# Three of five source one-hots per slot moved from VectorE to ScalarE in the spline stage of a four-layer graph network

### Which function is being tuned?

```python
bu = tent_basis(edge_attr[:, 0], 4)
bv = tent_basis(edge_attr[:, 1], 4)
basis = (bu[:, :, None] * bv[:, None, :]).reshape(-1, 16)
xj = x[edge_index[1]]                      # dst of the edge
msg = basis[:, 0:1] * (xj @ w2[0])
for k in range(1, 16):
    msg = msg + basis[:, k:k + 1] * (xj @ w2[k])
out = segment_sum(msg, edge_index[0])      # summed by src
x = layernorm(x + out)
```

### What was edited?

In each slot VectorE makes the one-hots of columns 0 and 1; the one of column 1 now stands after the sum of the corners. ScalarE makes those of columns 2 to 4, a slot ahead: a Square of (code - node) for each column, then one Relu of (1 - square) over all three in place. It gets its own copy of the codes and two semaphores, and TensorE waits for both makers. The rounding constant goes from 2^23 to 3 * 2^22, and a table of three identity blocks that nothing reads is dropped.

```diff
@@ -120,6 +120,7 @@
     LS = 5
     SLOTS = L // LS
     BLOCKS = J // LS
+    NEAR = 2
 
     PE_COLS = {"gat": 12, "cheb0": 14, "cheb1": 14, "gatv2": 14, "agnn": 14}
     PE_MOST = max(PE_COLS.values())
...
-    ROUND = float(1 << 23)
+    ROUND = float(3 << 22)
...
+        far_codes = sb("far_codes", [NP, SLOTS, LS])
...
-        stack3 = sb("stack3", [3 * D, D])
...
+        far_squared = sem("far_squared")
+        far_hots_made = sem("far_hots_made")
@@ -833,6 +836,7 @@
                     def turn_of(begin, end):
                         for c in range(SLOTS):
                             pe.wait_ge(slot_picked, picked_n.up())
+                            pe.wait_ge(far_hots_made, picked_n.at())
                             for t in range(LS):
                                 for lot in range(LOTS):
                                     ins = pe.matmul(ps[0:NP, lot, 0:PICKS * 3 * D], lot_hots[c][:, t, lot, :],
@@ -1134,18 +1138,54 @@
                         ins.then_inc(group_copied, 1)
                 slots_n = Count()
 
-                def high_parts():
+                hots_n = Count()
+
+                def far_codes_of(t0):
+
+                    nc.scalar.activation(far_codes[:, :, :].rearrange("p s t -> p (s t)"), src_f[:, bass.ds(t0, L)],
+                                         ACT.Copy).then_inc(far_squared, 1)
+                    squared.up()
+
+                def far_hots(c, reused=True):
+
+                    hots_n.up()
+                    if reused:
+                        act.wait_ge(slot_summed, hots_n.at(-SLOTS))
+                    act.wait_ge(far_squared, squared.at())
+                    for t in range(NEAR, LS):
+                        ins = nc.scalar.activation(lot_hots[c][:, t, :, :].rearrange("p l c -> p (l c)"),
+                                                   nodes16[:, 0:LOTS * NP], ACT.Square,
+                                                   bias=far_codes[:, c, t:t + 1], scale=-1.0)
+                    ins.then_inc(far_squared, 1)
+                    act.wait_ge(far_squared, squared.up())
+                    far = lot_hots[c][:, NEAR:LS, :, :].rearrange("p t l c -> p (t l c)")
+                    nc.scalar.activation(far, far, ACT.Relu, bias=1.0, scale=-1.0).then_inc(far_hots_made, 1)
+
+                def high_parts(t_next, reused=True):
 
                     for c in range(SLOTS):
                         act.wait_ge(slot_used, slots_n.up())
                         nc.scalar.activation(parts[:, c, :, 0:D], prod[:, c * LS:(c + 1) * LS, :], ACT.Copy)\
                             .then_inc(high_made, 1)
-
-                high_parts()
-                with act.Fori(0, CH - 1) as turn:
-                    slots_n.enter(turn, SLOTS)
-                    high_parts()
-                slots_n.leave(CH - 1)
+                        if c < SLOTS - 1:
+                            far_hots(c + 1, reused)
+                        elif t_next is not None:
+                            far_codes_of(t_next)
+                            far_hots(0)
+
+                squared = Count()
+                act.wait_ge(nodes16_made, 1)
+                far_codes_of(0)
+                far_hots(0, False)
+                high_parts(L, False)
+                per_turn = [(slots_n, SLOTS), (hots_n, SLOTS), (squared, SLOTS + 1)]
+                with act.Fori(0, CH - 2) as turn:
+                    for c, per in per_turn:
+                        c.enter(turn, per)
+                    high_parts(turn * L + 2 * L)
+                for c, per in per_turn:
+                    c.leave(CH - 2)
+                high_parts(None)
                 layer_norm()
                 apply(ACT.Sqrt, nodew[:, 7, :])
                 softmax_pass("agnn")
@@ -1297,8 +1337,6 @@
                 for i in range(PICKS):
                     vec.tensor_scalar(pick_of[:, i, :], pick, float(i - MID), None, ALU.is_equal)
                 vec.tensor_copy(src_f[:, :], lots_f[:, :])
-                for i in range(3):
-                    vec.tensor_copy(stack3[i * D:(i + 1) * D, :], ident[i * D:(i + 1) * D, i * D:(i + 1) * D])
                 vec.wait_ge(pe_for_vec, pe_n.up())
                 vec.tensor_copy(w_ihT[:, :], ps[:, 2, 0:3 * D])
                 for h in range(H):
@@ -1948,16 +1986,13 @@
                         settle()
                         vec.tensor_tensor(slot[:, :, 0:2, :], slot[:, :, 0:2, :], slot[:, :, 2:4, :], ALU.add)\
                             .then_inc(vec_done, 1)
-                        one_hot(1)
                         settle()
                         vec.tensor_tensor(msg, slot[:, :, 0, :], slot[:, :, 1, :], ALU.add).then_inc(slot_used, 1)
                         slots_n.up()
-                        one_hot(2)
-                        one_hot(3)
+                        one_hot(1)
                         vec.wait_ge(high_made, slots_n.at())
                         vec.tensor_tensor(mid, msg, high, ALU.subtract)
                         vec.tensor_tensor(msg, msg, high, ALU.subtract).then_inc(vec_done, 1)
-                        one_hot(4)
                         settle()
                         vec.tensor_tensor(low, msg, mid, ALU.subtract).then_inc(vec_done, 1)
                         settle()
```

### What did one profiled run look like?

One profiled execution on the slowest core, in us unless ns is written; L12 is line 12 of the kernel. 1 busy time (PEld: TensorE's weight loads), 2 busy tenths in 40 slices (PEclk: granted clock), 3 DMA queues, 4 the chain that ended last, 5 costly groups with the idle time before them and its releaser, 6 DMA issues.

```text
span 2522.9 us, 51149 instructions
## 1 busy us (share of the span) xinstructions
PE 1933.0 (77%) x20449; PEld 1695.6 (67%) x20449; DVE 1836.7 (73%) x4470; ACT 899.4 (36%) x913; POOL 1708.7 (68%) x1620
## 2 busy tenths in 40 slices
PE   2777877359995699967888946778878787599990
PEld 1777777259995699957888921445545454589990
DVE  7599998455654356535999863888888887699876
ACT  1377776325453154522444524000000000154542
POOL 7677775347775677765677751777777775667774
PEclk7888889579998799977999965999999999799995
DMA  6233333212222222214122215211111111422221
GB/s 225 75 115 114 114 114 100 91 36 74 74 67 51 46 70 77 60 31 170 52 66 65 55 24 241 50 50 50 50 49 50 50 49 40 144 79 68 68 62 21
DMA packets 83508, 194.79 MB, mean 77 GB/s; under 512 B 30864, under 2 KB 49624, under 8 KB 79554
## 3 DMA queue, kind: packets, MB, share of 16 engines
q1 hardware_dynamic: 31650, 139.14, 15.3%
q0 software_dynamic: 51744, 54.17, 11.6%
HBM read 107.89 MB, written 85.32 MB: 77 GB/s over the span
## 4 chain that ended last, share of the span: by engine, by line
PE 29%; DVE 25%; POOL 24%; issue 13%; ACT 5%; DMA 3%; ACTq 0%; DVEq 0%; POOLq 0%; SPq 0%
PE ps L768 26%; POOL edges_d L650 18%; DVE edges_d L1497 5%; POOL rows L650 3%; DVE rows L1225 3%; DVE edges_d L1424 3%; ACT scan L1025 3%; POOL agg L650 2%; DVE edges_d L1560 2%; PE ps L943 2%; DVE bigT L1497 1%; ACT edges_d L1010 1%; POOL starts_dram L653 1%; DVE agg L1191 1%; DMA starts_dram<-scan 1%
## 5 line engine op out<-in xcount | busy, mean ns | idle before, releaser
L650 POOL DMA_INDIRECT edges_d<-tab_y_dram,attr x425 | 432.1, 1017 | 183.5 <-issue 129.3
L768 PE MATMUL ps<-nodes,edges_d 125*128 125x160 bf16 x7140 | 498.2, 234 | 60.6 <-DVE nodes L1466 39.2
L768 PEld LDWEIGHTS ps<-nodes,edges_d 125*128 125x128 bf16 x7140 | 497.8, 98 | 61.2 <-DVE nodes L1466 39.6
L650 POOL DMA_INDIRECT rows<-tab_cheb_dram,src_i x374 | 384.2, 1027 | 148.6 <-issue 113.1
L768 PE MATMUL ps<-nodes,aggn 125*128 125x180 bf16 (+2 forms) x3546 | 393.3, 244 | 112.8 <-DVE rows L1225 54.4
L1225 DVE COPY_PREDICATED rows<-picks,ps 125x192 f32<-125x192 uint16 (+4 forms) x880 | 352.4, 403 | 138.0 <-PE ps L768 114.9
L838 PE MATMUL ps<-edges_d,scan 125*125 125x480 bf16 x1700 | 362.0, 369 | 110.6 <-DVE edges_d L1964 110.6
L838 PEld LDWEIGHTS ps<-edges_d,scan 125*125 125x125 bf16 x1700 | 226.8, 136 | 246.9 <-DVE edges_d L1964 115.4
L768 PE MATMUL ps<-nodes,agg 125*128 125x180 bf16 (+2 forms) x3564 | 335.8, 243 | 60.5 <-DVE rows L1225 60.1
L768 PEld LDWEIGHTS ps<-nodes,aggn 125*128 125x128 bf16 x3546 | 291.3, 101 | 119.1 <-issue 65.7
L768 PEld LDWEIGHTS ps<-nodes,agg 125*128 125x128 bf16 x3564 | 283.2, 101 | 66.2 <-DVE rows L1225 53.5
(11 more groups left out here) (362 smaller groups left out, 3052.3 us busy)
## 6 DMA issues: line engine op xcount, KB each, us to landing
src<-srcT_dram SPq DMA_DIRECT2D x70, 437.5 KB
scan_dram<-scan SPq DMA_DIRECT2D x17, 1700.0 KB
scan_dram<-scan SPq DMA_DIRECT2D x34, 425.0 KB
tab_y_dram<-edges_d SPq DMA_DIRECT2D x5, 2880.0 KB, 8.2
scanD_dram<-scan SPq DMA_DIRECT2D x34, 400.0 KB
starts_dram<-scan SPq DMA_DIRECT2D x2, 3400.0 KB, 13.9
edges_d<-tab_y_dram,attr POOLq DMA_INDIRECT x425, 2.6
src<-srcT_dram SPq DMA_DIRECT2D x18, 375.0 KB
```

Of the source, the lines that this page charges most:

```text
L650: pool.indirect_dma_start(o, None, table, bass.IndirectOffsetOnAxis(index, 0)).then_inc(s, SLOT)
L768: ins = pe.matmul(column_ps(name, i), hots_[b][lot][:, i * NP:i * NP + P], parts_[:, part, at:at + PICKS * w], start=(lot == 0 and part == 0),
```

### How fast was the old version?

| what | value |
|---|---|
| measured time, median of 3 | 2520.05 us (2520.05 to 2525.62) |
| span of the profiled execution | 2522.9 us |
| TensorE busy | 1933.0 us (77%) |
| VectorE busy | 1836.7 us (73%) |
| ScalarE busy | 899.4 us (36%) |
| GpSimd busy | 1708.7 us (68%) |
| gathers of the spline loop | 425, 432.1 us busy |
| one-hots of the spline loop on VectorE, first buffers | 340, 144.4 us busy |

### What was predicted before the run?

The prediction took GpSimd's gathers to bound the loop. It counted 17 us saved on each slot's third gather and about 1 us at the loop's end, and forecast 2502 us, range 2490 to 2520.

### Faster or slower?

The kernel now needs 1.9% more time.

The changed kernel took 2570.32 us, the median of four runs (2567.97 to 2577.18), beside 2522.84 us for the kernel before: a ratio of 1.0192, with a 95% interval of 1.018 to 1.0205. It is slower by 47 us, where 2502 us was forecast.

What follows compares the result with a forecast made beforehand.

Steps and rivals of the forecast that it cites:

- The pacemaker: In the loop's 85 slots of about 6.57 us, GpSimd sets the pace: 416 gathers hold it 423.3 us, issue 126.8 us.
- the stretch of the third gather: In each slot the third gather takes 1.15 us beside one-hots; it should return to 0.95, saving 17 us over 85 slots.
- The one-hot of 0.58 us: One VectorE one-hot per slot takes 0.58 us, its fellow 0.38; read as VectorE and GpSimd holding each other up.
- the 1.08 us gather of each slot: The first gather of each slot, the rest of the stretch, left as it is; 11 us more if it went too.
- The rival that was named: ScalarE needs over 6.6 us a slot and becomes pacemaker; at 7 us, 36 us more, about 2556 us; slower 0.06.

### Why was the prediction wrong?

**The pacemaker was named rightly.** The prediction said that GpSimd's gathers set the pace of the spline loop, that VectorE and TensorE wait for them, and that taking one-hots off VectorE gives nothing by itself. After the change VectorE waits 194 us for the rows instead of 90, over about as many slots, and the loop follows the gathers' own time: 50.8 us more of gathers, 47 us more of kernel.

**The step that failed was which VectorE instructions hold GpSimd up.** The prediction put the stretch of the third gather (1.15 us where 0.95 is normal) down to the one-hots that overlap it, and hoped for 17 us. What held it was the corner sum, the first addition of the four corners, which ended 0.83 us before the gather did; in the kernel before it held 81 gathers, for 16.3 us, and no gather ended so behind a one-hot. The change left the corner sum where it was: it still holds 48 gathers, for 13.5 us, so 2.8 us came back in place of the 17. With the second operand of the bitwise AND put in PSUM in both kernels, so that the AND holds no gather, moving the one-hots was worth nothing: 2512.18 us with them moved, 2507.42 without. The one-hot of 0.58 us, where others take 0.38, was read as a sign of this; but there the one-hot was late, and the gather beside it took its usual 0.95 us. That the two engines can hold each other up was right, of one-hots too (in the changed kernel they held 8 gathers, for 0.4 us in all); which instructions cost the time was not.

**The main cause of the loss was left "in place".** The prediction saw the 1.08 us gather of each slot, put its stretch at 11 us and left it in place without asking what stretches it; that term became 63.7 us. It is the bitwise AND of the picks, 1.41 us long, with both operands in SBUF: a gather that begins while it runs ends 0.82 us after the AND does. Before, the AND began 4.00 us after the rows' multiply and 0.1 us after a gather had started, so it missed that gather and met the next one only with its last 0.26 us, which cost 11.2 us in the whole loop. Without the three one-hots it begins after 3.24 us, with 0.7 to 1.35 us still to run when a gather starts, and costs 63.7 us. Three runs show it. With ScalarE's new work cut to a few elements the kernel stays at 2570.81 us. With three useless one-hots given back to VectorE, in the order of before, and ScalarE's work kept, it takes 2523.27 us. With the AND's second operand in PSUM, and all else as in the changed kernel, it takes 2512.18 us, and the 84 gathers that begin in the AND take 944 ns on average.

The Trainium skill, "SBUF — State Buffer", section "SBUF: two separate sides", describes a pair of ports that VectorE and GpSimd share as an exclusive lock: one of the two that starts first has it for the whole instruction and "the other fully blocks"; a VectorE instruction with two SBUF inputs takes part in this against a GpSimd one that reads SBUF. The gather reads its row indices from SBUF (the tile attr). For the gather the trace agrees: one that starts 0.1 us ahead of the AND goes through in 0.945 us, one that starts behind the AND's start ends 0.82 us after its end, and with one input moved to PSUM there is no wait. For the AND it does not: a gather that is already under way does not block it. In the kernel before, 81 ANDs began 0.1 us into a gather, and in the changed kernel 48 began 0.6 us into one; each took its 1.41 us.

**The rival that was named did not come.** ScalarE's Squares (2.22 us for three) and Relu (1.77 us) make 4.0 us a slot, where 4.3 was estimated; it never sets the pace, and with that work cut away the kernel took 2570.81 us. No rival had the AND come earlier. That it could do so was to be read from the timeline: the start of the AND sat 0.1 us behind the start of a gather, in nearly every slot.

### What carries over to other kernels?

When GpSimd's gathers set the pace, an instruction of VectorE matters by where it starts and what it reads, not by how long VectorE is busy: look at which of them ends a fixed time before each long gather, and check where they will stand after the change. Placing one operand of such an instruction in PSUM takes it out of the conflict at no price in its own time (1408 to 1405 ns here for the AND), and the kernel is then 58 us faster with the one-hots moved (2570 to 2512 us) and 18 us faster without (2526 to 2507 us). Work taken from an engine that waits anyway can cost time, because it moves the rest of that engine's work against its neighbours.

### What did the runs show of the hardware?

- A gather held by VectorE ends 0.81 to 0.83 us after the end of the instruction that holds it, whichever it is (the AND of 1.41 us, the multiply of 0.83, the corner sum of 0.48, a one-hot of 0.38, a subtraction of 0.32), and whether it lost 0.1 us or 1.2.
- The hold is one of order, and a loop locks onto it. The landing of the slot's last gather starts VectorE's chain, which then meets that same engine's next gathers at fixed offsets; in the kernel before, the AND missed the start of a gather by 0.1 us, slot after slot, and with the chain 0.76 us shorter it struck in 84 of 85 slots, mostly for 0.55 us or 1.02 us.
- The AND holds a gather only with both operands in SBUF: 84 gathers that began inside it took 1.70 us on average so, and 0.944 us with one operand in PSUM.
- A one-hot of 625 16-bit elements and a gather can each hold up the other. Of the 425 one-hots of the kernel before, 162 began 0.36 to 0.44 us ahead of a gather's end; all of these took 0.51 to 0.58 us instead of 0.38 and ended 0.14 to 0.16 us after the gather did. In 13 gathers (3 of the kernel before, 10 with VectorE's stream as before) the holder was a subtraction that began 0.11 to 0.13 us after the gather; in each a one-hot begun ahead of the gather ran until 0.2 us into it. The AND was never late beside a gather: it took 1.41 us in all 85 slots of either kernel.
